# Decoder layer on eight cores: scores from fp16 parts, GpSimd rounding for the down weights, split context loads, new orders

## The edit

- The scores take three fp16 products in place of one in fp32. Keys and queries are kept as a high and a low fp16 half. ScalarE writes the high half where it wrote the fp32 value. VectorE writes the low half of the context keys (`k_low`, four times) and of the queries (`q_low`, twice). For the own keys ScalarE makes one more copy (`k_seq_high`, twice) and GpSimd one more subtraction (`k_seq_low`, twice). Keys are scaled by 16, and the norm that divides them too.
- The two chunks of down weights (chunks 4 and 5) are no longer rounded by VectorE in four half chunks: ScalarE writes the magnitudes of a whole chunk to a bf16 tile (`pool_abs`), VectorE takes their maximum with a constant (`mx_floor`), and GpSimd does the two subtractions (`pool_add`, `pool_round`).
- The context and its key weights are loaded and split in two halves each.
- The job lists of all engines and the order of the loads are new. The load of `ffn2` now goes ahead of `wq`, and `ffn5` goes behind `wv` and `wo`.

```diff
 VW = HD + 1
 CHUNKS = 6
+BY_DVE = 4
 CW = 1024
 RMS_EPS, LN_EPS = 1e-6, 1e-5
 EXPONENT = 0x7F800000
 LIMIT = 60.0
 WSCALE = 256.0
+KSCALE = 16.0
 ROUND = 2.0 ** 22
 UNSEEN = 1e30
...
 PE_ORDER = [
-    ("warm", 0), ("warm", 2), ("features", 0), ("project", 0), ("project", 1), ("features", 1), ("project", 2), ("project", 3), ("combine_out", 0),
-    ("residual_in", 0), ("residual_in", 1), ("cumsum", 0), ("k_ctx", 0), ("k_ctx", 1), ("k_ctx", 2), ("spec_turn", 0), ("v_ctx", 0), ("k_ctx", 3),
-    ("spec_turn", 1), ("attn_out", 0), ("attn_out", 1), ("v_ctx", 1), ("v_ctx", 2), ("x1_turn", 0), ("k_sums", 0), ("v_ctx", 3), ("x1_turn", 1),
...
+    ("warm", 0), ("warm", 2), ("features", 0), ("project", 0), ("project", 1), ("features", 1), ("combine_out", 0), ("project", 2), ("project", 3),
+    ("residual_in", 0), ("residual_in", 1), ("cumsum", 0), ("k_ctx", 0), ("k_ctx", 1), ("spec_turn", 0), ("k_ctx", 2), ("k_ctx", 3), ("attn_out", 0),
+    ("spec_turn", 1), ("v_ctx", 0), ("v_ctx", 1), ("attn_out", 1), ("k_sums", 0), ("v_ctx", 2), ("x1_turn", 0), ("v_ctx", 3), ("x1_turn", 1),
+    ("q_project", 0), ("k_select", 0), ("k_seq", 0), ("q_project", 1), ("k_seq", 1), ("q_turn", 0), ("v_seq", 0), ("k_sums", 1), ("scores", 0),
+    ("scores", 1), ("k_select", 1), ("v_seq", 1), ("q_turn", 1), ("products", 0), ("scores", 2), ("scores", 3), ("scores", 4), ("products", 1),
...
 ACT_ORDER = [
+    ("features", 0), ("high", 0), ("square", 0), ("square", 1), ("k_scale", 0), ("root", 0), ("root", 1), ("high", 1), ("features", 1), ("high", 2),
+    ("m_out", 0), ("square", 2), ("high", 3), ("square", 3), ("root", 2), ("root", 3), ("high", 4), ("k_ctx", 0), ("k_ctx", 1), ("spec_turn", 0),
+    ("k_ctx", 2), ("spec_turn", 1), ("k_ctx", 3), ("v_ctx", 0), ("v_ctx", 1), ("ln_root", 0), ("ln_root", 1), ("x1_turn", 0), ("x1_turn", 1),
+    ("v_ctx", 2), ("k_sums", 0), ("mx_abs", 0), ("q_sq", 0), ("mx_abs", 1), ("q_root", 0), ("k_root", 0), ("v_ctx", 3), ("k_seq", 0), ("q_sq", 1),
+    ("k_seq", 1), ("q_turn", 0), ("q_root", 1), ("mx_abs", 2), ("v_seq", 0), ("k_sums", 1), ("k_seq_high", 0), ("k_root", 1), ("exp", 0),
+    ("v_seq", 1), ("exp", 1), ("mx_abs", 3), ("exp", 2), ("exp", 3), ("exp", 4), ("exp", 5), ("q_turn", 1), ("exp", 6), ("exp", 7), ("exp", 8),
...
 DVE_ORDER = [
+    ("tables", 0), ("norm_sum", 0), ("norm_sum", 1), ("unit", 0), ("unit", 1), ("key_bias", 0), ("low", 2), ("norm_sum", 2), ("low", 3),
+    ("norm_sum", 3), ("unit", 2), ("unit", 3), ("product", 0), ("low", 4), ("k_low", 0), ("product", 1), ("k_low", 1), ("k_low", 2), ("mx_scale", 0),
+    ("k_low", 3), ("stats", 0), ("stats", 1), ("scale", 0), ("scale", 1), ("mx_scale", 1), ("mx_add", 0), ("mx_round", 0), ("q_rope", 0),
+    ("mx_add", 1), ("q_scale", 0), ("k_turn", 0), ("mx_round", 1), ("q_rope", 1), ("q_low", 0), ("q_scale", 1), ("mx_add", 2), ("k_inv", 0),
+    ("mx_clip", 0), ("k_inv", 1), ("mx_round", 2), ("mx_scale", 2), ("k_turn", 1), ("mx_add", 3), ("q_low", 1), ("mx_round", 3), ("drain", 0),
...
 POOL_ORDER = [
-    ("ctx_low", 0), ("mx_unit", 0), ("hidden", 0), ("mx_unit", 1), ("mx_unit", 2), ("k_seq", 0), ("k_seq", 1), ("k_add", 0), ("mx_back", 0),
-    ("mx_back", 1), ("mx_unit", 3), ("k_add", 1), ("mx_unit", 4), ("mx_back", 2), ("mx_back", 3), ("mx_unit", 5), ("mx_back", 4), ("mx_back", 5),
+    ("ctx_low", 0), ("ctx_low", 1), ("mx_unit", 0), ("mx_unit", 1), ("hidden", 0), ("mx_unit", 2), ("mx_unit", 3), ("k_seq", 0), ("k_add", 0),
+    ("k_seq_low", 0), ("k_seq", 1), ("mx_back", 0), ("k_add", 1), ("mx_unit", 4), ("k_seq_low", 1), ("mx_unit", 5), ("mx_back", 1), ("mx_back", 2),
+    ("pool_add", 4), ("pool_round", 4), ("mx_back", 3), ("pool_add", 5), ("mx_back", 4), ("pool_round", 5), ("mx_back", 5),
 ]
 LOADS = [
-    "ident", "rope_q", "ctx_t", "wk_ctx", "idft", "w_ot", "cum", "wv_ctx", "mask", "ffn0", "ffn3", "ffn1", "fold", "wq", "rope_k", "ffn2", "wk", "ffn4", "ffn5", "wv", "wo",
+    "ctx_t1", "rope_q", "ident", "ctx_t0", "idft", "wk_ctx0", "w_ot", "mask", "wk_ctx1", "cum", "wv_ctx", "ffn0", "ffn3", "ffn1", "ffn2", "wq", "wk", "rope_k", "ffn4", "wv", "fold", "wo", "ffn5",
 ]
...
-        k_ctx_t = sb("k_ctx_t", NKV * T)[:].rearrange("p (g n) -> p g n", g=NKV)
+        k_ctx_t = sb("k_ctx_t", NKV * T)[:].bitcast(F16).rearrange("p (s g n) -> p s g n", s=2, g=NKV)
         k_seq_t = sb("k_seq_t", NKV * L)[:].rearrange("p (g n) -> p g n", g=NKV)
         k_plain_in, k_sin_in, q_t = ctx_in, kv_in["wv_ctx"], kv_in["wk_ctx"]
         k_plain, k_sin = (v[:].rearrange("p (g n) -> p g n", g=NKV) for v in (k_plain_in, k_sin_in))
+        q_pair = q_t[:].bitcast(F16).rearrange("p (s n) -> p s n", s=2)
+        k_seq_pair = kv_in["wk"][:].bitcast(F16).rearrange("p (s g n) -> p s g n", s=2, g=NKV)
         o_tok, o_t = k_sin_in[:].rearrange("p (s d) -> p s d", s=SLOTS), k_plain_in
-        SPLIT_NAMES = ("ctx_t", "wk_ctx", "wv_ctx")
-        SPLITS = ((ctx_in, ctx_pair, 1.0), (kv_in["wk_ctx"], wk_ctx_pair, WSCALE), (kv_in["wv_ctx"], wv_ctx_pair, WSCALE))
+        SPLITS = [(name, k, place[:, k * W:(k + 1) * W], pair[:, :, k], scale) for name, place, pair, scale in
+                  (("ctx_t", ctx_in, ctx_pair, 1.0), ("wk_ctx", kv_in["wk_ctx"], wk_ctx_pair, WSCALE)) for k in range(KD)]
+        SPLITS.append(("wv_ctx", 0, kv_in["wv_ctx"][:], wv_ctx_pair.rearrange("p s k n -> p s (k n)"), WSCALE))
         k_sum = sb("k_sum", KT * P)
         values = sb("values", KT * NKV * VW)[:].rearrange("p (t g e) -> p t g e", t=KT, g=NKV)
...
             for name in LOADS:
-                if name in tiles:
+                if name[:-1] in ("ctx_t", "wk_ctx"):
+                    k = int(name[-1])
+                    cols = slice(k * W, (k + 1) * W)
+                    sp.dma_start(tiles[name[:-1]][:, cols], a[name[:-1]][:, cols]).then_inc(S["d_" + name], 16)
...
-                    pool.wait_ge(S["split_high"], 1)
-                    high_part, low_part = (ctx_pair[:, part].rearrange("p k n -> p (k n)") for part in (0, 1))
-                    pool.tensor_tensor(low_part, ctx_in[:], high_part, ALU.subtract).then_inc(S["ctx_low"], 1)
+                    pool.wait_ge(S["split_high_" + SPLITS[i][0]], i + 1)
+                    _, _, src, pair, _ = SPLITS[i]
+                    pool.tensor_tensor(pair[:, 1], src, pair[:, 0], ALU.subtract).then_inc(S["ctx_low"], 1)
...
+                elif what == "k_seq_low":
+                    pool.wait_ge(S["k_seq_high"], i + 1)
+                    g = slice(2 * i, 2 * i + 2)
+                    pool.tensor_tensor(k_seq_pair[:, 1, g], k_seq_t[:, g], k_seq_pair[:, 0, g], ALU.subtract).then_inc(S["k_seq_low"], 1)
                 elif what == "mx_unit":
                     pool.wait_ge(S["mx_scaled"], i // 2 + 1)
                     pool.tensor_tensor(by_block(ffn[:, i]), by_block(ffn[:, i]), per_block(mx_blocks[:, 1, i]), ALU.mult)\
                         .then_inc(S["mx_unit_done"], 1)
+                elif what == "pool_add":
+                    pool.wait_ge(S["mx_floored"], i - BY_DVE + 1)
+                    pool.tensor_tensor(ffn[:, i], mx_mag[:, i - BY_DVE], ffn[:, i], ALU.subtract)\
+                        .then_inc(S["pool_added"], 1)
+                elif what == "pool_round":
+                    pool.wait_ge(S["pool_added"], i - BY_DVE + 1)
+                    pool.wait_ge(S["mx_back_done"], i - 1)
+                    pool.tensor_tensor(mx_q[:, i % 2], mx_mag[:, i - BY_DVE], ffn[:, i], ALU.subtract).then_inc(S["pool_rounded"], 1)
                 elif what == "mx_back":
                     pool.wait_ge(S["mx_clipped"], i + 1)
...
-                if what == "high":
-                    src, pair, scale = SPLITS[i]
-                    act.wait_ge(S["d_" + SPLIT_NAMES[i]], 16)
-                    act.activation(pair[:, 0].rearrange("p k n -> p (k n)"), src[:], ACT.Copy, scale=scale).then_inc(S["split_high"], 1)
+                if what == "k_scale":
+                    act.wait_ge(S["d_wk_col"], 16)
+                    act.activation(wk_plain, wk_col, ACT.Copy, scale=KSCALE).then_inc(S["wk_scaled"], 1)
+                    act.activation(wk_scale, wk_col, ACT.Copy, scale=KSCALE / WSCALE).then_inc(S["wk_scaled"], 1)
+                elif what == "high":
...
-                    act.activation(k_ctx_t[:, i], ps[:, k_bank[i]], ACT.Copy, scale=wk_scale).then_inc(S["k_ctx_out"], 1)
+                    act.wait_ge(S["wk_scaled"], 2)
+                    act.activation(k_ctx_t[:, 0, i], ps[:, k_bank[i]], ACT.Copy, scale=wk_scale).then_inc(S["k_ctx_out"], 1)
                 elif what == "v_ctx":
                     act.wait_ge(S["v_ctx_done"], i + 1)
                     act.activation(values[:, i, :, 0:HD], ps[:, v_bank[i]].rearrange("p (g d) -> p g d", g=NKV), ACT.Copy, scale=1.0 / WSCALE)\
...
                     act.wait_ge(S["q_turned"], i + 1)
-                    act.wait_ge(S["split_low"], 1)
-                    act.copy(q_t[:, i * W:(i + 1) * W], ps[:, 4 + i]).then_inc(S["q_t_out"], 1)
```

(102 more changed lines are left out.)

46 lines of the change are left out of this document (22 added, 24 removed).

## What the kernel has to compute

```python
def _L0_xattn_ref(x, h_ctx_kv, wq, wk, wv, wo, wk_ctx, wv_ctx, q_norm_w, k_norm_w):
    ...
    q = (x @ wq).reshape(B, L, NUM_HEADS, HEAD_DIM)      # 2, 256, 16, 128
    k = (x @ wk).reshape(B, L, NUM_KV_HEADS, HEAD_DIM)   # 4 key heads
    v = (x @ wv).reshape(B, L, NUM_KV_HEADS, HEAD_DIM)
    q = rms_norm(q, q_norm_w)
    k = rms_norm(k, k_norm_w)
    k_ctx = (h_ctx_kv @ wk_ctx).reshape(B, T, NUM_KV_HEADS, HEAD_DIM)
    v_ctx = (h_ctx_kv @ wv_ctx).reshape(B, T, NUM_KV_HEADS, HEAD_DIM)
    k_ctx = rms_norm(k_ctx, k_norm_w)
    q = q * cos + rotate_half(q) * sin
    k = k * cos + rotate_half(k) * sin
    k_full = jnp.concatenate([k_ctx, k], axis=1)
    ...
    scores = jnp.einsum('blhd,bmhd->bhlm', q, k_full) * scale + mask
    probs = jax.nn.softmax(scores, axis=-1)
    out = jnp.einsum('bhlm,bmhd->blhd', probs, v_full)
    return out.reshape(B, L, NUM_HEADS * HEAD_DIM) @ wo

def _L0_ffn_ref(x, w_gate, w_up, w_down):
    gate = _mx_linear(x, w_gate)      # inputs and weights rounded in blocks of 32 with a shared exponent
    up = _mx_linear(x, w_up)
    inter = jax.nn.silu(gate) * up
    return _mx_linear(inter, w_down)

x = _layernorm(x + _L0_attn_ref(x, L0_attn_W_q, L0_attn_W_kv, L0_attn_W_o), axis=-1)
x = _layernorm(x + _L0_xattn_ref(x, ctx_2048, ...), axis=-1)
x = _layernorm(x + _L0_ffn_ref(x, L0_ffn_w_gate, L0_ffn_w_up, L0_ffn_w_down), axis=-1)
```

## The kernel as it stood

| what | value |
|---|---|
| time before, median of 3 runs | 93.11 us (92.37 to 93.85) |
| time of the profiled execution | 92.18 us |
| span of its slowest core (core 2); all cores | 90.0 us; 88.6 to 90.0 us |
| busy PE, PEld | 81.8 us (91%), 59.1 us (66%) |
| busy DVE, ACT, POOL | 65.6 us (73%), 55.0 us (61%), 30.9 us (34%) |
| read from memory | 12.09 MB |

### Profiler output for the unedited kernel

How to read it: one execution, slowest core, us unless ns; L and a number is a source line. 1 busy time by engine, 2 the same in 40 slices (tenths; PEclk the granted TensorE clock), 3 DMA queues, 4 the chain that set the end, 5 groups by cost and what they waited for, 6 DMA issues and landing times.

```text
span 90.0 us, 1734 instructions; the slowest of 8 cores (88.6 to 90.0 us)
## 1 busy us (share of the span) xinstructions
PE 81.8 (91%) x591; PEld 59.1 (66%) x591; DVE 65.6 (73%) x157; ACT 55.0 (61%) x124; POOL 30.9 (34%) x27
## 2 busy tenths in 40 slices
PE   5999669999999999996999999999999989979930
PEld 5997647945474342873448899999869647849520
DVE  0000769799589849999998989987698683899741
ACT  0600585827876576677599679578665253986720
POOL 2000054000039600855058009998294008007000
PEclk9999999999999999999999999999999999999996
DMA  0969999999999999984100000000000000000001
GB/s 5 260 152 296 343 306 308 261 360 296 299 290 290 370 368 320 310 302 198 58 7 0 0 0 0 7 0 0 0 0 0 0 7 0 0 0 0 7 0 29
DMA packets 3895, 12.26 MB, mean 136 GB/s; under 512 B 688, under 2 KB 1328, under 8 KB 3632
## 3 DMA queue, kind: packets, MB, share of 16 engines
q1 hardware_dynamic: 3456, 11.83, 41.4%
q10 hardware_dynamic: 432, 0.33, 1.9%
HBM read 12.09 MB, written 0.07 MB: 135 GB/s over the span
## 4 chain that ended last, share of the span: by engine, by line
PE 38%; DMA 29%; SPq 15%; DVE 9%; ACT 5%; issue 2%
DMA wv<-in_wv 29%; PE ps L872 13%; PE ps L852 11%; SPq L268 10%; SPq L278 5%; PE ps L900 3%; PE ps L813 2%; PE ps L903 2%; ACT L430 1%; PE ps L880 1%; PE ps L958 1%; DVE small L492 1%; ACT w_t L439 1%; DVE small L479 1%; PE ps L943 1%
## 5 line engine op out<-in xcount | busy, mean ns | idle before, releaser
L319 POOL TENSOR_TENSOR ffn<-ffn,mx_blocks 128x1024 f32<-128x1024 f32 x6 | 11.5, 1914 | 17.3 <-DVE mx_blocks L635 17.2
L326 POOL TENSOR_TENSOR mx_s<-mx_q,mx_blocks 128x1024 bf16<-128x1024 bf16 x6 | 11.5, 1914 | 17.2 <-DVE mx_q L652 17.2
L430 ACT ACTIVATE probs<-ps,small 128x256 f32<-128x256 f32 x24 | 12.6, 566 | 5.2 <-PE ps L852 4.6
L872 PE MATMUL ps<-values,probs 128*128 128x129 f32 x96 | 13.1, 278 | 0.1
L872 PEld LDWEIGHTS ps<-values,probs 128*128 128x128 f32 x96 | 12.1, 191 | 1.6 <-ACT probs L430 0.7
L715 PE MATMUL ps<-warm 128*128 128x128 bf16 x146 | 11.2, 250 | 1.1 <-DVE warm L467 1.1
L715 PEld LDWEIGHTS ps<-warm 128*128 128x128 bf16 x146 | 10.7, 115 | 1.9 <-DVE warm L467 1.1
L640 DVE SCALAR_TENSOR_TENSOR ffn<-ps,ffn 128x512 f32<-128x512 f32 x12 | 8.1, 677 | 1.9 <-ACT ps L459 1.9
L852 PE MATMUL ps<-wk_ctx,k_ctx_t 128*128 128x256 f32 x32 | 8.7, 385 | 0.0
L630 DVE TENSOR_REDUCE mx_blocks<-ffn 128x32 f32<-128x1024 f32 x6 | 7.1, 1211 | 2.2 <-DMA ffn<-in_ffn 2.2
L648 DVE SCALAR_TENSOR_TENSOR mx_q<-ps,ffn 128x512 bf16<-128x512 f32 x12 | 8.2, 681 | 0.2
(11 more groups left out here) (154 smaller groups left out, 157.3 us busy)
## 6 DMA issues: line engine op xcount, KB each, us to landing
ffn<-in_ffn SPq DMA_DIRECT2D x6, 512.0 KB, 18.3
wq<-in_wq SPq DMA_DIRECT2D x1, 2048.0 KB, 20.8
wo<-in_wo SPq DMA_DIRECT2D x1, 2048.0 KB, 29.4
ctx_t<-in_ctx_t SPq DMA_DIRECT2D x1, 512.0 KB, 8.6
wk_ctx<-in_wk_ctx SPq DMA_DIRECT2D x1, 512.0 KB, 9.9
wv_ctx<-in_wv_ctx SPq DMA_DIRECT2D x1, 512.0 KB, 9.5
wk<-in_wk SPq DMA_DIRECT2D x1, 512.0 KB, 22.2
wv<-in_wv SPq DMA_DIRECT2D x1, 512.0 KB, 26.0
```

Of the source, the lines that this page charges most:

```text
L319: pool.tensor_tensor(by_block(ffn[:, i]), by_block(ffn[:, i]), per_block(mx_blocks[:, 1, i]), ALU.mult)\
L326: pool.tensor_tensor(by_block(mx_s[:, i % 2]), by_block(mx_q[:, i % 2]), per_block(mx_blocks[:, 2, i]), ALU.mult)\
L430: act.activation(probs[:, i], ps[:, SBANKS[i % 3], 0:GW], ACT.Exp, bias=other_bias if kt == KT - 1 else shift, scale=k_rms[:, kt * NKV + g ...
L872: last = pe.matmul(ps[:, o_bank(g, r), r * VW:(r + 1) * VW], probs[:, i, r * P:(r + 1) * P], values[:, kt, g], start=(i % KT == 0 and r == ...
```

## Expected

The prediction took TensorE to set the pace where the change acts. Its terms, 2.5 + 0.5 - 0.5 + 0.2, save about 2.7 us and give 90.4 us, with a range of 88.6 to 92.6 us.

## Timing with the edit

New time over old: 1.048, so slower.

The changed kernel takes 98.09 us (median of 4 runs, 97.22 to 98.88) where the kernel before, on the same chip, takes 93.34 us (median of 4, 92.37 to 93.85). The ratio is 1.048, with a 95% interval of 1.031 to 1.065: slower by 4.8%, some 4.5 us. Ratios here are taken only from runs without the disturbance that in some executions lengthens the cores of one die at a lower clock, so a ratio can differ from the quotient of the medians beside it (here 1.051). The forecast was 90.4 us.

What follows compares the result with a forecast made beforehand.

Steps and rivals of the forecast that it cites:

- TensorE sets the pace, and what it saves is saved: Scores and products: TensorE is the limit; fp16 scores over 24 units save about 2.5 us, all on the path.
- An earlier load of wv gains 0.5 us, the steps ahead of the first score cost little: Before the first score: wv lands about 1.7 us earlier, perhaps 0.5 us reaching the path, as query steps now stand ahead.
- Four low halves before the first norm take 0.5 us: Before the first norm: four low halves of context keys, 2.8 us on VectorE, may take back 0.5 us.
- GpSimd goes from 15.4 to 23.1 us of 28 us, which still fits: GpSimd in the two stretches: four added subtractions of 1.9 us, and the own keys' low halves besides, still fit.
- 0.2 us of gain: Near the end of VectorE's list: the rounding of the last chunk leaves it, worth 0.2 us at most.
- The other side: Low halves and GpSimd's four subtractions delay first norm, first scores and turned gate weights: 95.2 us; chance of slower 0.10.

## Looking back

### Why the prediction was wrong

**The main cause.** The change makes the kernel slower because GpSimd's last rounding subtraction for the down weights (2.1 us) meets VectorE's quantisation of the activations behind the second norm. (Times of single steps are those of core 0, where no other core is named. The heads are the output product of the attention; the stage of scores runs from the first product with the values to the end of the heads, the tail from there to the end of the down product.) A VectorE step on 128x4 numbers, 0.17 us of work, takes 2.05 us, until GpSimd is done. TensorE is idle for 2.5 us, its granted clock falls to 0.53, close to the 1.2 GHz level, and the gate product takes 1.92 us in place of 1.05 us. The held step alone is worth about 2 us (5.5 us from the heads to the turned activations on all eight cores, 3.6 us without the meeting), the clock another 1.4 to 1.6 us on seven cores (9.1 to 9.3 us from the turned activations to the end of the down product; 7.7 us on core 6, whose clock stayed at 1.00). With that subtraction left out the ratio to the kernel before fell from 1.048 to 1.010; with all work kept and the subtraction only told to wait until the activations are quantised, it fell to 1.012 (1.006 to 1.018). So about 3.5 of the 4.8% lie in this one meeting (by the medians of all runs 2.7 of 5.1%).

That this is a lock between the two engines is what the Trainium skill, "SBUF — State Buffer", section "Who interferes with whom", states: a VectorE instruction in a two-port mode, which `tensor_scalar` is among those that can enter, and a GpSimd instruction exclude each other for the whole length of the one that came first. The trace agrees: the short step, a `tensor_scalar`, begins 0.10 us behind GpSimd's and ends 0.03 us behind it. The same section says that a VectorE step with at most one SBUF input outside these modes doesn't contend. Here too the trace agrees: a rounding step that reads PSUM and SBUF took its usual 0.68 us while GpSimd subtracted beside it.

**"TensorE sets the pace, and what it saves is saved": the step that failed in the stage of scores.** The size on TensorE was right: with three fp16 products a unit of scores took 0.33 us in place of 0.45 us (forecast 0.34 us). The limit moved. Before the change VectorE was busy 23.3 of the stage's 28.6 us on core 0, after it 24.4 of 27.1 us, and the chain of waits runs through its rounding steps for long parts. The stage got 1.5 us shorter, not 2.5 us. Two kernels show it. With one small VectorE step moved ahead, so that the first product with the values came 1.3 us earlier, the heads ended no earlier, at a clock of 1.00. With one of the three fp16 products issued, and 5.3 us left out on TensorE, the stage took 27.3 us, against 27.1 us. Its clock was lower too (0.94), so this alone would prove little; but between 56 and 72 us the clock was 1.00, and there TensorE was busy for 13.1 us and VectorE for 15.4 us. The forecast counted the eight steps that leave VectorE's list (5.4 us) and left out the two maxima that join it (1.91 and 0.85 us).

**"An earlier load of wv gains 0.5 us, the steps ahead of the first score cost little."** The wait for the load of wv did go, but from the queries to the first product with the values it takes 2.9 us longer. VectorE's list is full there (15.5 of 16.6 us) with rounding, the low half of the queries (a residue in fp16 that VectorE makes) and steps lengthened beside GpSimd: 1.64 us for one of 0.69 us, 1.53 us for another of 0.69 us. With the reciprocal of the key norms moved ahead the first product came 1.3 us earlier, and nothing of it was left at the end of the heads (75.7 us, before the move 75.6 us); the time stayed at 1.047. So these 2.9 us are not a loss of their own to be added up: the stage that follows is bound by the other lists. What first product and stage leave together is a loss of 1.4 us. It goes with the 1.0 to 1.2% (about 1 us) that stay once the meeting is gone: even then the change is no gain. Which of its parts holds this rest is not shown.

**"Four low halves before the first norm take 0.5 us."** They took nothing: from the start of the running sum to the turn of the normed rows it is 16.0 us before and after. In another kernel, which had only the fp16 scores in the old lists, four such steps placed by hand did delay this point by 2.1 us, and that kernel took 1.038 times the time before. What the halves cost depends on their places in VectorE's list.

**"GpSimd goes from 15.4 to 23.1 us of 28 us, which still fits."** This is the step that missed the outcome. The work did fit as a sum (18.9 of the stage's 27.1 us on core 0). But GpSimd's time is not free for VectorE: one subtraction reached into the serial part behind the heads, where VectorE has no other work to do while it waits. The tail, for which 0.2 us of gain was forecast, lost 3.7 to 3.9 us on seven of eight cores and 2.3 us on core 6.

**The other side.** A kernel slowed to 95.2 us by delayed low halves and GpSimd's subtractions was named, and the chance of a slower kernel put at 0.10. It had the right engine and not the mechanism, which is that a running GpSimd instruction stops such a VectorE step outright; the clock was not in it.

**A false trail.** On the slowest core of the profile TensorE waited 2.9 us for the load of w_ot, and this looked like the largest cause. On the seven others that wait is at most 1.2 us and moves nothing, and with the product that needs w_ot put back behind the projections the heads ended no earlier (75.6 to 76.3 us, against 75.0 to 76.0 us). It can still lengthen the slowest core: core 6 took 95.4 us, the next one 94.4 us. How often is not shown.

### What to carry to other kernels

Before work moves to GpSimd, list the VectorE steps that will run beside it, and keep every long GpSimd instruction out of the short serial chains (norms, quantisation): a wait that holds it back can be worth more than its own length (here 3.4% of some 93 us, for an instruction of 2.1 us). A saving on the busiest engine counts only up to the next list; if the runner-up is busy 80% of the stage, ask which of its steps the saved time will wait for. Read the marks on all cores before a wait of the slowest one is called a cause.

### What was not expected of the hardware

- An idle stretch of 2.49 us on TensorE, behind 2.6 us of products on zeros and 0.6 us of transposes at full clock, was followed on core 0 by a granted clock of 0.58, 0.50 and 0.76 in the next stretches (81.2 to 82.0, 82.0 to 83.6 and 83.6 to 86.0 us). The gate product then took 1.92 us in place of 1.05 us. With a wait of 0.6 us at the same place the clock stayed at 1.00. The Trainium skill, "TensorE: Matmul & The Clock Gate", section "What's actually happening", states that the throttled state is the default and activity releases it. The trace agrees in part: the clock was lost behind an idle stretch and was back at 1.00 while TensorE worked on (85 to 86 us). But core 6 had the same idle stretch of 2.49 us and kept 1.00, so the stretch alone doesn't decide it.
- Less work on TensorE lowered its clock: with two of three score products left out it was granted 0.94 and 0.89 (cores 0 and 6) over a stage that had 1.00. Moving one VectorE step of 0.24 us did the same to four of eight cores (0.94).
- GpSimd is slowed as well, but by less: its 128x512 product took 1.60 and 1.72 us where the same instruction took 1.27 us before.
